# Order of loads and stores in one DMA queue of a binary 3x3 convolution kernel

**Trace summary.** The page is one execution under the profiler, slowest core; times in us unless marked ns, Lnnn a source line. Parts: engine busy times, 40 slices in busy tenths (PEclk is TensorE's granted clock), DMA queues, the critical chain, the costliest instruction groups (busy, mean ns, idle before and its releaser), DMA issues.

```text
span 578.6 us, 6962 instructions
## 1 busy us (share of the span) xinstructions
PE 495.9 (86%) x2313; PEld 402.5 (70%) x2313; DVE 531.0 (92%) x597; ACT 498.0 (86%) x388; POOL 389.0 (67%) x306
## 2 busy tenths in 40 slices
PE   0158999999888989989999899999998998999993
PEld 0057777777777777777777677777777777777772
DVE  2458999999999999999999999999999999999855
ACT  3999999999988899899898999999989989998520
POOL 1377777786676768677676776777777767676800
PEclk9999999999999999999999999999999999999998
DMA  7993499999999999999999999999999999996555
GB/s 280 418 424 156 174 374 383 391 395 370 376 382 363 373 396 382 383 382 389 367 373 395 401 378 387 392 389 380 390 396 409 367 398 389 377 377 259 223 205 240
DMA packets 28404, 206.57 MB, mean 357 GB/s; under 512 B 3665, under 2 KB 3665, under 8 KB 20177
## 3 DMA queue, kind: packets, MB, share of 16 engines
q1 hardware_dynamic: 28368, 206.13, 92.1%
HBM read 103.35 MB, written 102.76 MB: 356 GB/s over the span
## 4 chain that ended last, share of the span: by engine, by line
DVE 55%; DMA 17%; issue 15%; PE 5%; ACT 2%; DVEq 0%; SPq 0%; ACTq 0%
DVE xt L456 14%; DVE xt L464 13%; DVE tuples L412 12%; DVE pk L441 10%; DMA xt<-in_x_dram 9%; DMA out_dram<-xt 8%; PE conv L342 4%; DVE botf L449 4%; DVE chan L419 1%; DVE group L434 1%; ACT junk L276 1%; PE conv L351 1%; DVE spread L424 1%; ACT s L283 0%; SPq L163 0%
## 5 line engine op out<-in xcount | busy, mean ns | idle before, releaser
L342 PE MATMUL conv<-pk,wT 128*128 128x448 f32 x2016 | 469.2, 383 | 39.5 <-DVE xt L456 39.3
L342 PEld LDWEIGHTS conv<-pk,wT 128*128 128x128 f32 x2016 | 375.1, 190 | 105.5 <-issue 61.5
L243 POOL TENSOR_SCALAR xt<-xt,xscale,xbias 128x1568 f32<-128x1568 f32 x128 | 281.4, 2211 | 72.5 <-ACT s L283 72.4
L283 ACT ACTIVATE s<-xt,group 128x3136 bf16<-128x3136 f32 x64 | 185.5, 2898 | 2.3 <-DVE group L434 2.3
L464 DVE SCALAR_TENSOR_TENSOR xt<-bot,oscale,xt 128x1792 f32<-128x1792 int16 x64 | 126.9, 1984 | 2.8 <-ACT bot L291 2.8
L270 ACT ACTIVATE junk<-xt 128x3136 bf16<-128x3136 f32 x64 | 108.2, 1691 | 24.4 <-DMA xt<-in_x_dram 24.4
L291 ACT ACTIVATE bot<-conv 128x1792 int16<-128x1792 f32 x64 | 93.9, 1467 | 36.1 <-PE conv L342 36.0
L456 DVE SCALAR_TENSOR_TENSOR xt<-conv,oscale,xt 128x1792 f32<-128x1792 f32 x64 | 117.8, 1840 | 6.5 <-PE conv L351 6.2
L441 DVE SCALAR_TENSOR_TENSOR pk<-s 128x1568 fp32r<-128x1568 bf16 x64 | 115.3, 1801 | 5.8 <-ACT s L283 5.8
L412 DVE BATCH_NORM_STATS2 tuples<-xt 128x6 f32<-128x448 f32 x192 | 103.8, 606 | 14.5 <-DMA xt<-in_x_dram 14.2
L276 ACT ACTIVATE junk<-xt,chan 128x3136 bf16<-128x3136 f32 x32 | 92.8, 2899 | 0.0
(11 more groups left out here) (42 smaller groups left out, 64.2 us busy)
## 6 DMA issues: line engine op xcount, KB each, us to landing
xt<-in_x_dram SPq DMA_DIRECT2D x64, 1568.0 KB, 12.5
out_dram<-xt SPq DMA_DIRECT2D x64, 896.0 KB, 6.7
out_dram<-xt SPq DMA_DIRECT2D x64, 672.0 KB, 11.1
wraw<-in_L_conv_weight_dram SPq DMA_DIRECT2D x1, 576.0 KB, 12.0
bn<-in_L_conv_gamma_dram SPq DMA_DIRECT2D x1, 0.5 KB, 10.7
bn<-in_L_conv_beta_dram SPq DMA_DIRECT2D x1, 0.5 KB, 10.9
bn<-in_L_conv_bn_mean_dram SPq DMA_DIRECT2D x1, 0.5 KB, 11.0
bn<-in_L_conv_bn_var_dram SPq DMA_DIRECT2D x1, 0.5 KB, 13.0
```

The source lines that it names most:

```text
L243: pool.tensor_scalar(part, part, xscale[:, h:h + 1], xbias[:, h:h + 1], ALU.mult, ALU.add)\
L283: act.activation(s[:, h, :, :].rearrange("c h w -> c (h w)"), xt[n % NB][:, h, :], ACT.Sign, scale=-1.0, bias=group[n % 2][:, h, 0:1]).the ...
L342: last = pe.matmul(conv[:, c, 0:CHUNK], wT[:, t, :], pk[n % 2][:, c * ROWS + ky:(c + 1) * ROWS + ky, kx:kx + W], start=(t == 0), stop=(t = ...
```

**Old kernel.**

- median of 3 runs: 577.97 us
- the profiled execution: 580.37 us
- span of its profile: 578.6 us
- VectorE (DVE) busy: 531.0 us, 92%
- ScalarE (ACT) busy: 498.0 us, 86%
- TensorE (PE) busy: 495.9 us, 86%
- GpSimd (POOL) busy: 389.0 us, 67%
- the 16 DMA engines, busy share of the span: 92%
- bytes moved: 206.57 MB, mean 357 GB/s

**Computes.**

```python
def binary_conv3x3(x, w):
    scale = mean(abs(w), axis=(1, 2, 3))
    return conv(x, scale * sign(w), padding=1)

def layer(x):
    out = sign(x)
    out = binary_conv3x3(out, weight)
    inv = gamma * rsqrt(bn_var + 1e-5)
    out = out * inv + (beta - bn_mean * inv)
    return out + x

return x + layer(groupnorm(x, groups=32))   # x: (64, 128, 56, 56) float32
```

**Change tried.** Only the order in which SyncE issues changes. For one turn n it was: first image part 1 of pair n-1; second image part 0 and first image part 0 of pair n; both loads of pair n+4; second image part 1 of pair n. Now it is: second and first image part 1 of pair n-1; the load of the second image of pair n+4; second image part 0 of pair n; the load of the first image of pair n+4; first image part 0 of pair n. The order of the four stores among themselves is the same, the loads of a pair change places, and what each transfer waits for is unchanged.

```diff
             for n in range(P + 1):
                 if there(n - 1):
+                    store_second(n - 1, 1)
                     store_first(n - 1, 1)
+                if n >= 1 and there(n + NB - 1):
+                    load(n + NB - 1, 1)
                 if there(n):
                     store_second(n, 0)
-                    store_first(n, 0)
                 if n >= 1 and there(n + NB - 1):
                     load(n + NB - 1, 0)
-                    load(n + NB - 1, 1)
-                if there(n):
-                    store_second(n, 1)
+                if there(n):
+                    store_first(n, 0)
```

**Effect.** Change in run time: +5.3%.

The changed kernel took 609.53 us (median of 4 runs, 608.91 to 609.96), the kernel before beside it 578.24 us. The ratio is 1.0531, with a 95% interval of 1.0489 to 1.0572: 5.3% slower. The prediction was 575.0 us with a range of 569 to 581 us.

A forecast was written before the change was run, and what follows sets the result against it. The prediction took VectorE as the bound, with the DMA engines full close behind. VectorE's 2.0 us of load waits plus about 1 us of idle time, 3 us off 577.97, gave 575.0 us, range 569 to 581 us.

The forecast's parts named there:

- Two limits lie close together: Between start and end: VectorE busy 97.65 and 99.38 of 100 us, DMA engines full at 381 to 389 GB/s; VectorE sets the pace.
- Data should arrive earlier: Loads between start and end: issued earlier, so ScalarE's wait for loads, 22.8 us, about 1 us a pair, should mostly go.
- ScalarE's microsecond is mostly slack: ScalarE's wait of about 1 us a pair hardly matters, since VectorE idles only 2.35 and 0.62 us per 100 us stretch.
- The counter-case: Loads' waits hold ready stores; first image's load behind second's, 1.7 us later per pair; about 593 us; slower: chance 0.18.

**Why the prediction was wrong.**

**The main cause.** The change put the second image's load ahead of the first image's in DMA engines that were full. ScalarE needs the first image's data first, and this load now took 12.2 us on average from issue to landing, against 8.4 us before. It landed 2.1 us later in its turn, the signs came late, VectorE waited for them (12.9 us between 100 and 500 us, none before), its stores went out late, and with them the next loads into the same buffer. The turn went from 16.72 to 17.88 us. With the two loads swapped and nothing else changed, the kernel took 623.56 us in place of 578.95. With the second image's load alone moved forward, it took 613.59 us, though ready stores were held only 3.6 us in the whole run.

Stores that were ready and had to stand behind a waiting load are the second thing that the change brought, 82.6 us in all. With waits put in front of the same stores and no load moved, the kernel took 604.17 us; but there they were held 202.5 us. Three kernels that held stores by such waits lost 0.12 to 0.14 us for each us of holding. By that, 82.6 us would be about 11 us of the 31.3 us (an estimate, and rather too much, as the table shows).

| what was changed in the kernel before | first image's load in flight, us | ready stores held in all, us | VectorE waits for signs, us | VectorE waits for loads, us | time lost, us |
|---|---|---|---|---|---|
| nothing | 8.4 | 0 | 0 | 2.0 | 0 |
| the whole change | 12.2 | 82.6 | 12.9 | 0 | 31.3 |
| loads swapped | 13.1 | 0 | 11.7 | 0 | 44.6 |
| second image's load alone forward | 13.1 | 3.6 | 14.2 | 0 | 34.6 |
| first image's load alone forward | 8.8 | 122.3 | 0 | 31.8 | 29.8 |
| both waits, no load moved | 9.0 | 202.5 | 0 | 14.8 | 25.2 |
| a wait ahead of the second image's store | 9.0 | 154.3 | 0.6 | 9.5 | 22.0 |
| a wait ahead of the first image's store | 8.6 | 77.7 | 0.7 | 4.2 | 10.8 |

The waits are those between 100 and 500 us, the flights means over 27 turns. The table falls in two. Where the second image's load goes first, VectorE waits for signs and not for loads. Where stores are held and the first image's load stays ahead, VectorE waits for the second image's load, which leaves last of the two, and hardly for signs. The changed kernel has all the marks of the first kind and none of the second, because its second image's load lands 8.9 us earlier in the turn than before. The Trainium skill, page "DMA: Bandwidth & Descriptors", section "Anatomy of one DMA — SWDGE (gpsimd) path", says that a DMA's semaphore wait takes place on the issuing sequencer and not in the DMA engines; the traces of this hardware queue agree, with 155.2 us of SyncE's waiting for landings when one load alone stood in front of a store.

**"Two limits lie close together" was right, and not used.** Before the change, the DMA engines had a share of 1.00 to 1.01 in the steady part and VectorE 97.65 to 99.38 us of 100. The prediction read VectorE as the only one that mattered and priced the change by VectorE's waits. But here, with full DMA engines, the load that went out earlier was paid for by the other: the second image's load got 4.9 us shorter (13.0 to 8.1 us), the first image's 3.8 us longer (8.4 to 12.2 us).

**"Data should arrive earlier" failed.** This is the step that turned a forecast gain of 3 us into a loss of 31.3 us. It held for the second image's data, for which VectorE had waited only 2.0 us before. It failed for the first image's. In the turn read from the traces, its load did leave sooner: 1.3 us after VectorE had finished the first image's part 0 (315.30 to 316.57), against 2.4 us before (305.85 to 308.29). But it then took 12.62 us, where ScalarE could start on it 9.2 us after the issue before (308.29 to 317.53), because the second image's load and a held store stood just ahead of it. So it came about 2.2 us later in that turn. ScalarE's wait for loads did not go; it rose from 22.8 to 54.4 us between 100 and 500 us.

**"ScalarE's microsecond is mostly slack" was right only for the first microsecond.** It was slack as long as the ring around it was shorter than VectorE's work. Such a ring goes from a buffer's last store to its landing, the load, the signs or statistics, VectorE's finish and the next such store, and runs over two turns. One was there to be read before: the trace of the kernel before has stretches where a ring through the second image's load is the chain,

```profile
179.49 11.72 DMA out_dram<-xt
191.21 0.02 issue
191.22 0.34 SPq L163
191.56 0.04 issue
191.61 13.12 DMA xt<-in_x_dram
```

and from the store at 179.49 to VectorE's end of the same part two turns later, at 213.67 (212.06 + 1.61), it is 34.2 us, 17.1 us a turn, beside a mean turn of 16.72. In such stretches it had no slack at all. From the landing of that load to the end of VectorE's finish it is 8.9 us (204.73 to 213.67). In the changed kernel the ring goes through the first image's load and ScalarE, where this takes 14.3 us (292.96 to 307.27), and it measured 17.9 us a turn. The Trainium skill's page "Perfetto Trace Analysis", section "Optimization Strategy" under "Identifying Performance Opportunities", reads a gap that repeats on the engine that should be saturated as a possible sign of too few buffers. This trace fits that: VectorE's wait for signs comes 15 times in 400 us, and the loads wait for stores from their own buffer. A sixth buffer was not tried.

**The counter-case had both mechanisms and too small a size.** It named held stores, and the first image's load behind the second's. It counted 1568 KB ahead of that load in place of 896 KB, 1.7 us, and let a third of it through, 0.57 us a turn, which gave 593 us. But in the changed queue the second image's part 0 (896 KB) leaves just ahead of that load too, and the flight grew by 3.8 us. The turn grew by 1.16 us, twice the 0.57.

**What stays open.** The effects do not add up, so how the 31.3 us divide between the order of the loads and the held stores is settled only so far: with the holding nearly gone the loss was as large (34.6 us), and the estimate for the holding is about 11 us. The changed kernel with the first image's load in the forward place of the second's, and the second's behind it, was not run. ScalarE's wait for loads does not tell the two apart, as it rose in both kinds (52.1 us with both waits). The granted clock over 100 to 500 us was 0.99 in the changed kernel and 0.97 with the loads swapped, against 1.00 before and with the waits alone. One hundredth of the 348.46 us for which TensorE was busy there is 3.5 us, an estimate of the clock's share in the changed kernel; it was not separated.

**What to carry to other kernels.**

Of two loads that compete in full DMA engines, the one whose reader comes first goes first: swapping two adjacent lines cost 7.8% here. An earlier issue is no gain for a load if another transfer is put just ahead of it: here the load left 1.1 us sooner and came 2.2 us later. In an in-order DMA queue, a transfer that waits for something should stand behind every transfer that will be ready before that wait ends; add up for how long ready stores are held, not for how long the queue waits. When the DMA engines are full, look for the ring store, landing, load, compute, store, and compare its length per turn with the turn before calling any wait in it slack.

**What the runs showed of the hardware that was not expected.**

- Moving no bytes and adding no wait, only the order of two adjacent 1568 KB loads, moved the time by 44.6 us (578.95 to 623.56).
- Holding ready 896 KB stores had a steady price in this kernel: 77.7, 154.3 and 202.5 us of holding cost 10.8, 22.0 and 25.2 us.
- VectorE's packing instruction, the same in all kernels, took 1780 ns on average before and 1929 ns in the changed kernel; it took 1898 and 1931 ns in the two others that have the second image's load first, and 1780 ns with the waits alone. Why is open.

```profile
L441 DVE SCALAR_TENSOR_TENSOR pk<-s 128x1568 fp32r<-128x1568 bf16 x48 | 85.5, 1780 | 0.0
```

```profile
L442 DVE SCALAR_TENSOR_TENSOR pk<-s 128x1568 fp32r<-128x1568 bf16 x44 | 84.9, 1929 | 12.9 <-ACT s L284 12.9
```
